# Attention over head pairs on eight cores: placements queued ahead of the shift row, a third buffer for two of the operands, two units weighted together, and two tiles of each chunk's probabilities added by VectorE

**Trace summary.** One profiled execution on the slowest core, in us unless ns is written; L12 is line 12 of the kernel. 1 busy time (PEld: TensorE's weight loads), 2 busy tenths in 40 slices (PEclk: granted clock), 3 DMA queues, 4 the chain that ended last, 5 costly groups with the idle time before them and its releaser, 6 DMA issues. The chain is left out here.

```text
span 658.6 us, 6910 instructions; the slowest of 8 cores (653.2 to 658.6 us)
## 1 busy us (share of the span) xinstructions
PE 565.0 (86%) x2302; PEld 277.2 (42%) x2302; DVE 437.6 (66%) x814; ACT 280.4 (43%) x462; POOL 332.9 (51%) x158
## 2 busy tenths in 40 slices
PE   1757899798799879869987996999998997999885
PEld 0434453343354334324433542444334454544453
DVE  7658579679269647926973792664127768888475
ACT  2545444344334424533442443343443312788621
POOL 9300858759567846855785776676961200000000
PEclk9957999899989979998997999899997899999999
DMA  8092811820740271073017106200000000000000
GB/s 215 36 204 92 190 65 43 188 77 1 168 127 1 49 175 65 0 158 112 1 33 159 65 0 145 48 1 1 1 0 0 1 0 1 0 1 1 1 1 16
DMA packets 15957, 40.27 MB, mean 61 GB/s; under 512 B 3617, under 2 KB 6049, under 8 KB 15922
## 3 DMA queue, kind: packets, MB, share of 16 engines
q1 hardware_dynamic: 15922, 39.83, 24.2%
HBM read 6.20 MB, written 0.26 MB: 10 GB/s over the span
## 5 line engine op out<-in xcount | busy, mean ns | idle before, releaser
L575 POOL TENSOR_TENSOR prob_sum<-prob_sum,probs 128x1024 f32<-128x1024 f32 x92 | 245.2, 2666 | 85.8 <-ACT probs L649 79.7
L649 ACT ACTIVATE probs<-ps_s 128x512 f32<-128x512 f32 x256 | 146.5, 597 | 188.3 <-PE ps_s L829 185.2
L721 DVE TENSOR_REDUCE maxima<-ps_p 128x1 f32<-128x512 f32 x224 | 146.6, 683 | 117.8 <-PE ps_p L868 116.4
L837 PE MATMUL ps_o<-probs,v_tm 128*64 128x512 f32 x512 | 143.2, 639 | 0.0
L868 PE MATMUL ps_p<-k_hi_lo,q_hi_twice 128*128 128x512 f32 x224 | 101.4, 467 | 29.3 <-issue 22.9
L828 PE MATMUL ps_s<-q_hi_twice,k_hi_lo 128*128 128x512 f32 x256 | 115.8, 452 | 6.1 <-DMA q_lo_shift<-shift_fm 3.1
L829 PE MATMUL ps_s<-q_lo_shift,k_hi_one 128*128 128x512 f32 x256 | 104.4, 408 | 0.0
L828 PEld LDWEIGHTS ps_s<-q_hi_twice,k_hi_lo 128*128 128x128 f32 x256 | 50.7, 198 | 85.4 <-ACT probs L649 68.9
L868 PEld LDWEIGHTS ps_p<-k_hi_lo,q_hi_twice 128*128 128x128 f32 x224 | 43.0, 197 | 89.9 <-issue 67.3
L575 POOL TENSOR_TENSOR prob_sum<-probs 128x1024 f32<-128x1024 f32 x16 | 38.8, 2422 | 69.1 <-ACT probs L649 69.1
L1703 POOL TENSOR_TENSOR rest_fm<-h_fm_e,x_fm 128x256 f32<-128x256 f32 x2 | 1.4, 724 | 129.4 <-DVE h_fm_e L1732 129.4
(11 more groups left out here) (274 smaller groups left out, 637.0 us busy)
## 6 DMA issues: line engine op xcount, KB each, us to landing
swapped<-rot SPq DMA_DIRECT2D x30, 256.0 KB, 2.4
q_hi_twice<-swapped SPq DMA_DIRECT2D x28, 256.0 KB, 4.4
k_hi_lo<-rot SPq DMA_DIRECT2D x16, 256.0 KB, 5.9
q_lo_shift<-rot SPq DMA_DIRECT2D x16, 256.0 KB, 7.0
k_hi_lo<-swapped SPq DMA_DIRECT2D x14, 256.0 KB, 5.4
k_hi_one<-swapped SPq DMA_DIRECT2D x14, 256.0 KB, 7.4
q_hi_twice<-q_hi_twice SPq DMA_DIRECT2D x4, 256.0 KB, 4.1
x_tm<-in_x SPq DMA_DIRECT2D x2, 256.0 KB, 2.8
```

The costliest lines, as they stand in the source:

```text
L575: pool.tensor_tensor(prob_sum[c][:], first[:], probs[u % 4][:], ALU.add).then_inc(added, 1)
L649: act.activation(probs[u % 4][:, h], ps_s[:, i % BANKS], ACT.Exp, scale=DH ** -0.5).then_inc(exp_done, 1)
L721: dve.tensor_reduce(maxima[:, c, j:j + 1], ps_p[:, bank], AX.X, ALU.max).then_inc(prep_read[bank], 1)
L837: last = pe.matmul(ps_o[own[h], :], t.v_tm[:, k], probs[u % 4][:, h], start=(k == 0), stop=(k == TT - 1))
```

**Old kernel.**

| | before |
|---|---|
| median of 3 runs | 660.88 us (659.29 to 661.57) |
| profiled execution, its own time | 660.43 us |
| its span, slowest core | 658.6 us |
| PE, DVE, POOL, ACT busy | 565.0, 437.6, 332.9, 280.4 us |
| weighting with v, L837 | 512 matmul records, 143.2 us |
| maxima, L721 DVE | 224 of 683 ns; idle before them 117.8 us, nearly all for PE |
| adding tiles of probabilities, L575 POOL | 92 of 2666 ns and 16 of 2422 ns |
| rotation on DVE, L672, L677, L687 | 1492, 1801, 1943 ns each |

**Task.**

```python
q = _apply_rope_subspace((c_q @ w_up_q.T).reshape(b, s, H, DH).transpose(0, 2, 1, 3), DR)
k = _apply_rope_subspace((c_kv @ w_up_k.T).reshape(b, s, H, DH).transpose(0, 2, 1, 3), DR)
v = (c_kv @ w_up_v.T).reshape(b, s, H, DH).transpose(0, 2, 1, 3)
scores = jnp.einsum('bhqd,bhkd->bhqk', q, k) / np.sqrt(DH)
attn = jax.nn.softmax(scores, axis=-1)
out = jnp.einsum('bhqk,bhkd->bhqd', attn, v)
out = out.transpose(0, 2, 1, 3).reshape(b, s, H * DH) @ w_out.T + residual
```

**Modification.** Pair m now uses buffer m mod 3 of `q_hi_twice` and `k_hi_lo`. The low part of the keys is made ahead of that of the queries, and its placement follows at once. From pair 3 on, these placements stand in the DMA queue ahead of the previous pair's shift row, and the other four placements behind it. Maxima of steps 2 to 6 take slots 3 to 41, four of every five. Two units are weighted back to back after every second unit. In each chunk VectorE adds tiles 4 and 5 to each other, into the space of `h_fm`, and GpSimd adds their sum, so that it makes six additions for seven. The maximum over the two chunks is a reduction for an elementwise maximum. A scratch area for DMAs is made smaller.

```diff
         elif n == 1:
             self.maxima = [0] * 9 + [1, 1, 1] * 10 + [1, 1] + [0] * 7
             self.turn, self.project = 42, {14: [(0, 0)], 15: [(0, 1)], 17: [(1, 0)], 18: [(1, 1)]}
-            self.vector = rope_at(2, (), (0, 0)) | rope_at(3, (20, 23, 26, 29, 32, 35), (43, 45))
+            self.vector = rope_at(2, (), (0, 0)) | rope_at(3, (20, 23, 26, 29, 32, 35), (40, 44))
             self.act = {0: [("hi", 2, 0)], 1: [("hi", 2, 1)], 5: [("take", 3, 0)], 6: [("take", 3, 1)], 10: [("hi", 3, 0)], 13: [("hi", 3, 1)]}
         else:
-            self.maxima = [0] * 6 + [1, 1, 1] + [1, 1, 2] * 2 + [1, 1, 1] + [1, 1, 0] * 6 + [1, 1, 2, 1, 1]
-            self.maxima += [0] * (3 * UNITS - len(self.maxima))
+            self.maxima = [0] * 3 + [1, 1, 1, 1, 0] * 7 + [1, 1, 1, 1] + [0] * 6
             self.turn, self.project = 42, {11: [(0, 0)], 12: [(0, 1)], 14: [(1, 0)], 15: [(1, 1)]}
-            self.vector = rope_at(n + 2, (18, 21, 24, 27, 30, 33), (43, 45))
+            self.vector = rope_at(n + 2, (18, 21, 24, 27, 30, 33), (37, 44))
             self.act = {4: [("take", n + 2, 0)], 5: [("take", n + 2, 1)], 9: [("hi", n + 2, 0)], 12: [("hi", n + 2, 1)]}
         for i in range(2):
             if n >= 1 - i:
                 for slot, part in zip(late_slots(n), ("normalise", "add_y")):
                     self.vector.setdefault(slot[i] + 1, []).append((part, 2 * n - 1 + i))
+            if 2 * n + i < 2 * PAIRS - 1 and n >= 0:
+                self.vector.setdefault(PAIR_AT[i], []).append(("pair_add", 2 * n + i))
         if n >= PAIRS - 2:
             self.project = {}
         if n == PAIRS - 1:
             self.maxima = [0] * 3 * UNITS
             for k in range(LAST_SUMMED + 2, TT):
                 self.vector.setdefault(3 * (UNITS - TT + k) + 2, []).append(("add_late", k))
-        self.act, self.vector = ({k: [x for x in v if x[0] in ("normalise", "add_y", "add_late") or x[1] < PAIRS] for k, v in w.items()}
+        self.act, self.vector = ({k: [x for x in v if x[0] in ("normalise", "add_y", "add_late", "pair_add") or x[1] < PAIRS] for k, v in w.items()}
                                  for w in (self.act, self.vector))
     def maxima_before(self, slot):
         return sum(self.maxima[:slot])
+
+
+def added_with(k):
+
+    return k - (k >= PAIR_TILES[1])
 def rope_at(m, rope, lo):
...
     at = {}
     for i, slot in enumerate(rope):
         at.setdefault(slot, []).append((("sin", "cos", "add")[i % 3], m, i // 3))
-    for o, slot in enumerate(lo):
+    for o, slot in zip((1, 0), lo):
         at.setdefault(slot, []).append(("lo", m, o))
     return at
...
 TAKE_FROM = 4
 LOWEST = float(np.finfo(np.float32).min)
 BLOCK = 32
-SUMS_AT, OUT_AT = (6, 29), (18, 39)
+ADDS, PAIR_TILES, PAIR_AT = 6, (4, 5), (19, 41)
+SUMS_AT, OUT_AT = (11, 35), (21, 46)
 LAST_SUMS_AT, LAST_OUT_AT = (6, 33), (18, 43)
 FIRST_LANE_AT = 47
 LAST_SUMMED = 3
-SCALE_AT = (3, 10)
+SCALE_AT = (4, 12)
+LAST_SCALE_AT = (3, 10)
 BANKS = 3
+AHEAD = 3
+EARLY_FROM = 3
 def which_maximum(r):
...
-    q_hi_twice = [[sb(f"q_hi_twice{p}{h}", [P, S], F32R) for h in range(2)] for p in range(2)]
-    k_hi_lo = [[sb(f"k_hi_lo{p}{h}", [P, S], F32R) for h in range(2)] for p in range(2)]
+    q_hi_twice = [[sb(f"q_hi_twice{p}{h}", [P, S], F32R) for h in range(2)] for p in range(AHEAD)]
+    k_hi_lo = [[sb(f"k_hi_lo{p}{h}", [P, S], F32R) for h in range(2)] for p in range(AHEAD)]
...
     first_cos_done = sem("b_first_cos")
+    pair_sum = t.h_fm[:].rearrange("p (h q) -> p h q", h=2)
+    pair_added = sem("b_pair_added")
...
                 for i in range(2):
                     sp.dma_start(swapped[o][i:P:2, :], rot[o][1 - i:P:2, :]).then_inc(swapped_in[o], 16)
-        later = list(t.w)
-        swap(0)
-        for m in range(PAIRS):
-            p = m % 2
-
+        def place_wide(m):
+
+            wide = m % AHEAD
             sp.wait_ge(hi_done, 2 * m + 1)
-            if m >= 2:
-                sp.wait_ge(qk_done, 2 * UNITS * (m - 1))
-            (q_hi, k_hi), (q_lo, k_lo) = ([x[:].bitcast(F32) for x in xs] for xs in (swapped if m else first_hi, rot))
+            if m >= AHEAD:
+                sp.wait_ge(qk_done, 2 * UNITS * (m - AHEAD + 1))
+            q_hi, k_hi = (x[:].bitcast(F32) for x in (swapped if m else first_hi))
             for h in range(2):
-                sp.dma_start(raw(q_hi_twice[p][h], own[h]), q_hi[own[h]]).then_inc(kept_placed[h], 16)
+                sp.dma_start(raw(q_hi_twice[wide][h], own[h]), q_hi[own[h]]).then_inc(kept_placed[h], 16)
             for h in range(2):
-                sp.dma_start(raw(q_hi_twice[p][h], other[h]), q_hi[own[h]]).then_inc(kept_placed[h], 16)
+                sp.dma_start(raw(q_hi_twice[wide][h], other[h]), q_hi[own[h]]).then_inc(kept_placed[h], 16)
             sp.wait_ge(hi_done, 2 * (m + 1))
             for h in range(2):
                 if m == 0:
                     sp.dma_start(k_halves[h][other[h]].bitcast(F32), k_hi[own[h], 0:QC]).then_inc(half_placed[h], 16)
-                sp.dma_start(raw(k_hi_lo[p][h], own[h]), k_hi[own[h]]).then_inc(kept_placed[h], 16)
+                sp.dma_start(raw(k_hi_lo[wide][h], own[h]), k_hi[own[h]]).then_inc(kept_placed[h], 16)
+            sp.wait_ge(lo_done, 2 * m + 1)
+            for h in range(2):
+                sp.dma_start(raw(k_hi_lo[wide][h], other[h]), rot[1][own[h]]).then_inc(lo_placed[h], 16)
+
+        def place_rest(m):
+
+            p = m % 2
+            q_lo, k_hi = rot[0], (swapped if m else first_hi)[1][:].bitcast(F32)
             sp.wait_ge(lo_done, 2 * (m + 1))
             if m < 2:
                 sp.wait_ge(const_set, CONSTS)
-            for h in range(2):
-                sp.dma_start(raw(k_hi_lo[p][h], other[h]), k_lo[own[h]]).then_inc(lo_placed[h], 16)
+            else:
+                sp.wait_ge(qk_done, 2 * UNITS * (m - 1))
             for h in range(2):
                 sp.dma_start(raw(q_lo_shift[p][h], own[h]), q_lo[own[h]]).then_inc(rest_placed[h], 16)
                 sp.dma_start(raw(k_hi_one[p][h], own[h]), k_hi[own[h]]).then_inc(rest_placed[h], 16)
+
+        def place_shift(m):
+
+            bank, before = uses["turn", m]
+            sp.wait_ge(prep_read[bank], before + 1)
+            for h in range(2):
+                row = slice(shift_row[h], shift_row[h] + 1)
+                sp.dma_start(raw(q_lo_shift[m % 2][h], row).rearrange("o (t q) -> o t q", t=TT),
+                             shift_fm[h * TT:(h + 1) * TT, :].bitcast(F32)).then_inc(shift_in, 16)
+
+        later = list(t.w)
+        swap(0)
+        for m in range(PAIRS):
+
+            if 0 < m < EARLY_FROM:
+                place_shift(m - 1)
+            place_wide(m)
+            if m >= EARLY_FROM:
+                place_shift(m - 1)
+            place_rest(m)
             for name in later[(m - 1) * len(later) // WEIGHT_PAIRS:m * len(later) // WEIGHT_PAIRS] if 1 <= m <= WEIGHT_PAIRS else ():
                 sp.dma_start(t.w[name][:], d[name]).then_inc(t.weights_in, 16)
             if m + 1 < PAIRS:
                 swap(m + 1)
-
-            bank, before = uses["turn", m]
-            sp.wait_ge(prep_read[bank], before + 1)
-            for h in range(2):
-                row = slice(shift_row[h], shift_row[h] + 1)
-                sp.dma_start(raw(q_lo_shift[p][h], row).rearrange("o (t q) -> o t q", t=TT),
-                             shift_fm[h * TT:(h + 1) * TT, :].bitcast(F32)).then_inc(shift_in, 16)
+        place_shift(PAIRS - 1)
         sp.wait_ge(shift_in, 32 * PAIRS)
         sp.wait_ge(t.weights_in, 16 * len(t.w))
...
                 pool.wait_ge(out_done, c)
             pool.tensor_tensor(o_norm[:], o_raw[:], recip[:], ALU.mult).then_inc(norm_done, 1)
+        def scales(n, u):
+            for i in range(2):
+                if n >= 1 - i and u == (LAST_SCALE_AT if n == PAIRS - 1 else SCALE_AT)[i]:
+                    scale(2 * n - 1 + i)
+
         for n in range(PAIRS):
             for c in range(NQC):
                 for k in range(1, LAST_SUMMED + 1 if (n, c) == (PAIRS - 1, NQC - 1) else TT):
                     u = c * TT + k
-                    pool.wait_ge(exp_done, 2 * (UNITS * n + u + 1))
+                    if k == PAIR_TILES[0]:
+                        scales(n, u)
+                        continue
+                    if k == PAIR_TILES[1]:
+                        pool.wait_ge(pair_added, 2 * n + c + 1)
+                        second = pair_sum
+                    else:
+                        pool.wait_ge(exp_done, 2 * (UNITS * n + u + 1))
+                        second = probs[u % 4][:]
                     if k > 1:
-                        pool.wait_ge(added, 7 * (2 * n + c) + k - 1)
+                        pool.wait_ge(added, ADDS * (2 * n + c) + added_with(k) - 1)
                     elif n > 0:
                         pool.wait_ge(sum_done, 2 * n + c - 1)
                     first = probs[(u - 1) % 4] if k == 1 else prob_sum[c]
```

(50 more changed lines are left out.)

**Effect.** The edit saved 3.3% of the run time.

| | before | after |
|---|---|---|
| median of four runs each | 661.23 us | 641.19 us |
| lowest | 659.29 us | 638.59 us |
| span of the slowest core, profiled execution | 658.6 us | 636.8 us |
| PE, DVE, POOL busy | 565.0, 437.6, 332.9 us | 536.8, 462.4, 303.3 us |

The ratio is 0.9674, with a 95% interval of 0.9624 to 0.9723, so about 21.5 us were gained. The median of one die differs by up to 4.5 us from one run of the changed kernel to another (629.5 to 634.0 us), so a difference of 2 us between two medians is hardly clear of that.

The account below looks back on a forecast made before the run. TensorE, busy 50.4 of a step's 58 us, was taken as the bound. Savings of 52 us less some 13 us given back left about 39 us net, hence 622 us, with a range of 611 to 640 us.

Parts of the forecast that it names:

- the placements: Head of a step: third buffer and earlier issue remove 22.9 us of stalls and 10 us of slow TensorE clock.
- weighting in twos: TensorE's weighting: a switch between shapes goes in every second unit, 0.2 us times 64, 13 us saved.
- VectorE's additions: Two additions a step, near 2 us each, bring VectorE to about 43 us of a step of about 50.
- what VectorE gives back: Slots 3 to 42, VectorE full: it holds TensorE back by 1 to 2.5 us in each of six steps.
- the turn of the shift: TensorE waits 9.5 us there for a tiny maximum; a reduction in its place frees perhaps 6 us.
- TensorE's wait for the shift row: Queued behind 256 KB placements, the shift row may cost 1 us a step at its end.

**Why the prediction had the direction right and the size wrong.**

The forecast was 622 us, within 611 to 640 us, from 52 us of savings less 13 us given back; 641.19 us was measured, and the ratio of 0.9674 makes it 639.7 us. So 39 us were forecast and 21.5 us gained (24 us by the median spans of the cores).

**The main cause of the gain: the placements.** With only the earlier placements, the third buffer, the new slots of the maxima and of some small work, and the new reduction, the kernel took 636.34 us, 0.9637 of the time before (0.9616 to 0.9658). That is the whole measured gain. With the placements put back and all else as changed it took 694.2 us; on the two cores whose clock held best it spanned 671.4 and 675.4 us, for 631.6, and TensorE stood still 33.8 and 33.2 us for the placements. The forecast for this part was 32.9 us (22.9 us of stall and 10 us of slow clock); steps 2 to 6 lost 27.2 us on core 4. The new slots were never run without the new placements, so their own share is open.

**The sum, part by part.** Added one after the other, by median spans: the parts just named brought 655.4 to 632.2 us, weighting in twos then 632.2 to 623.1 us, and VectorE's additions took it back to 631.6 us. The last two came out at nothing together because one gained 9.1 us and the other lost 8.5.

**The step that failed: what VectorE gives back.** I took it that VectorE would hold TensorE back by 1 to 2.5 us in each of six steps, and that the turn would save 6 us: between nothing and 9 us of new waits in all. TensorE's waits for VectorE, at the maxima and at the turn of the shift, went from 15.3 us (5.8 and 9.5) to 33.3 us (22.7 and 10.6), 18 us more. In steps 2 to 6 on core 4 they grew with each part: 11.7 us before, 13.9 with the placements alone, 17.0 with weighting in twos too, 24.4 with the additions too. The forecast's allowance was about what the additions alone cost, 2.0 us a step (10.1 us in these five steps); that the same VectorE work would hold TensorE back more once the step was shorter, it put at nothing. With the maxima read over half their columns, TensorE's work being the same, a step on core 4 went from 53 to 49.0 us, its clock from 0.94 to 1.00, and the median span from 631.6 to 609.0 us. So relieving VectorE was worth 22.6 us, where I had allowed 13 us for it and the shift row together; but this also takes away waits that the kernel before had. VectorE was busy only 41.7 of 53 us a step. The last 28 us of the step had no gap, while it idled several times before them.

**The additions moved to VectorE cost 8.5 us.** With them taken out, and GpSimd at seven additions, the median span fell from 631.6 to 623.1 us, and TensorE's waits for VectorE in steps 2 to 6 from 24.4 to 17.0 us. Each took 1.21 us, less than the 2 us I had allowed, and yet nearly all of that time came back as a longer step: the second one stands right ahead of the reduction for which the turn of the shift waits. GpSimd, which they relieve, held ScalarE for only 1.9 us without them. Beside single weighting the additions made no clear difference (632.2 to 633.6 us, less than the 4.5 us by which the median of one die can differ from run to run). I take it that this is because GpSimd with seven additions then held ScalarE for 10 to 20 us, which they bring to 5.0 us.

**Weighting in twos saved TensorE's time and little of the kernel's.** I had 13 us for it. The weighting records did lose 14.7 us (143.2 to 128.5). But with single weighting put back the median span grew by only 2.0 us, and the median of one die differs by up to 4.5 us from run to run. It grew by 9.1 us without the additions on VectorE (623.1 against 632.2 us), and by 8.3 us with the maxima halved (609.0 against 617.3). Steps 2 to 6 on core 4 show it more plainly: weighting in twos was worth 2.3 us there in the changed kernel, 11.7 us without the additions and 7.1 us with the maxima halved. So most of its gain was turned into waits for VectorE.

Another 5.5 us went in steps 0 and 1, 114.3 us for 108.8. There the placements come no earlier than before the change, and TensorE stands still for them longer than with single weighting, up to 3.4 us for 2.3 on core 4; behind the longest of these stalls its granted clock over 10 us was 0.58, for 0.83 with single weighting. In the last step of attention, which has no maxima, weighting in twos gained 2.1 us (46.5 to 44.4). A further 4.1 us of the difference lies behind attention, in code that is the same in both, where TensorE's granted clock over the first 20 us was 1.00 with twos and 0.74 with single weighting on core 4; why is open. The Trainium skill, page "TensorEngine Tiling (Array Packing)", section "Key Properties", states that a change of the tiling mode drains TensorE; the trace agrees in so far as the first product behind a weighting (128x128 behind 128x64) hands over after 0.33 us in the kernel before, where 0.23 us is usual.

**The turn of the shift.** The tiny maximum did get shorter, from a median of 2.03 to 0.18 us. The wait for it did not, 9.5 to 10.6 us, because VectorE came to it later. With the additions out the wait did fall, from 7.9 to 5.6 us in steps 2 to 6, still less than the 6 us saved that I had. A shorter last link in a queue that is behind saves nothing unless the queue does.

**The rest.** TensorE's wait for the shift row at a step's start did not grow: one of 3.1 us, at the first step, in both kernels. My 1 us a step for it was not there.

On core 4 the account reads: start and steps 0 and 1, from 164.9 to 173.4 us, 8.5 us lost; steps 2 to 6, from 286.4 to 257.6 us, 28.8 us gained; the last step of attention, from 45.6 to 44.4 us, 1.2 us gained; what is behind attention, from 161.7 to 156.3 us, 5.4 us gained, though the change does not touch it, and on core 6 of the changed kernel it took 160.3 us; 26.9 us in all. Core 4 was the slowest core before the change; over all cores the medians differ by 24 us.

**What to carry to other kernels.**

Where a stall of the busiest engine is taken away, ask which engine then has no gap in that stretch, and count its queue there and not over the whole step: one with 20% of a step free can be full for half of it. Work moved from an idle-looking engine to that one is paid for twice, by its time and by what stands behind it in the queue. Try the parts of a change with and without each other: here the additions cost next to nothing beside single weighting (1.4 us) and 8.5 us beside weighting in twos. And read a gain stage by stage: part of what looked like the last step's gain lay in code that the change does not touch.

**What the runs showed of the hardware.**

- A VectorE product of two operands in SBUF takes 1.2 us (128x1024) when GpSimd stands still, and 1.6 to 3.4 us when it meets GpSimd's additions. In the changed kernel the multiplication by the sine took 1.22 us at 305.07 us, with GpSimd waiting, and 2.20 us at 315.98 us, with GpSimd adding. All 15 additions of probabilities took 1.209 to 1.219 us, since GpSimd was waiting for each of them. The maximum of two 128x16 operands took a median of 2.03 us, the reduction over the same numbers as one operand 0.18 us. The Trainium skill, page "SBUF — State Buffer", section "Who interferes with whom", states that a VectorE instruction with two inputs in SBUF contends with a GpSimd instruction that reads SBUF, and that one with at most one such input, outside the two-port modes, doesn't; the trace agrees in both: with VectorE's additions left out the reduction took 0.19 us at 273.77 us, in the middle of an addition of GpSimd (272.27 to 274.63 us).
- So relief of VectorE is worth less than it counts: with the maxima halved the reductions were shorter by 8.4 us a step (32 of 0.68 to 0.42 us), but VectorE's busy time fell only from 41.7 to 36.4 us, as its products took longer beside GpSimd (those with the cosine at a median of 2.41 us, for 1.60).
- Short waits can cost clock as well, but they do not each time. With the maxima halved, TensorE's longest wait in a steady step was 1.3 us and its granted clock on core 4 was 1.00, the level of 2.4 GHz, in every one of them. In the changed kernel the waits were up to 2.1 us. On core 4 the step from 225 us took 54.2 us at a clock of 0.94, which was 0.52 over its first 6 us and 1.00 over nearly all of the rest; on core 7, with the same waits, it ran at 1.00 and took 51.5 us.
- A low granted clock is not always the work of the stall beside it. With the old placements core 4 stood still 5.7 us in a step whose clock was 0.78, but its clock also stayed at 0.81 through the 40 us behind the stall; on core 3, which stood still 5.4 us in a step, it was 0.92, and the step took 60.9 us.
